# Rounding constant in one operation, conditioner pieces set by step tables, and tile-outer batches in a two-layer FFN kernel

## The chip, the cores and the metric

One core of a Trainium2 chip runs the whole program. The metric is the device time of one execution in microseconds (us). TensorE (PE) multiplies and transposes, VectorE (DVE), ScalarE (ACT) and GpSimd (POOL) work elementwise, and SyncE (SP) issues every DMA. Each engine runs its own instructions in order and waits on semaphores for the others.

## The reference

Two layers over x of shape 4 x 512 x 512. Each layer first conditions x with a side input f (scans along the tokens in both directions), then applies a feed-forward net and adds the result to x.

```python
def cond(r, k, v, w, u, time_emb):            # k = v = f
    tf = sigmoid(sum(time_emb, -1)); decay = exp(-exp(w)) * (0.5 + 0.5 * tf)
    ek = exp(minimum(k, 30.0)); ekv = ek * v
    # a = a * decay + ekv_t, b = b * decay + ek_t, forward (nf, df) and backward (nb, db)
    euk = exp(minimum(u + k, 30.0))
    num = nf + nb - ekv + euk * v
    den = df + db - ek + euk
    return sigmoid(r) * (num / maximum(den, 1e-8)) * (0.8 + 0.2 * tf)

def mx(t):                                    # blocks of 32 along the last dimension
    s = maximum(max(abs(blocks)) / 448, 1e-30)
    return fp8_e4m3(blocks / s) * s
y = cond(x, f, f, w0, u0, c)                  # layer 0
h = silu(mx(y) @ mx(gate_w).T) * (mx(y) @ mx(up_w).T)
x = x + mx(h) @ mx(down_w).T
y = cond(x, f, f, w1, u1, c)                  # layer 1: 8 experts of rank 128, top 2
x = x + sum_e combine[:, e] * (y @ Wa[e] @ Wb[e])
```

The gate and up weights are 2048 x 512, the down weight is 512 x 2048.

## The kernel before

**Units.** Layer 0 is a list of 128 units, each one tile of 128 x 512 that goes through the fp8 rounding: 48 weight tiles "w", 16 tiles of conditioned input "y" (batch, token tile) and 64 tiles of hidden activations "h" (batch, quarter q of the 2048 hidden columns, token tile i). `unit_order` lists them: 12 weight tiles and the 4 y tiles of batch 0, then for each batch the h tiles with q outer and i inner. In batch 0 three weight tiles of the next quarter stand behind each h tile; in the last quarter of batches 0 to 2 the four y tiles of the next batch stand between the h tiles. Every engine walks this list with an index u; it runs stages of different units in one step.

**One unit.** DVE finds the block maxima (`largest`, L925; for an h tile first the product of silu and the up bank, L917), their scales (L933) and reciprocals (L938). POOL divides (`normalise`, L461). ACT makes the rounding constant in two operations, an fp8 number `rc` (L597) and from it a float constant (L604). In units before batch 1 the constant lies in SBUF (`rr`), later in PSUM (`ps_t`). Two units later DVE adds the constant (`round_up`, L900) and subtracts it (`round_off`, L906), and POOL multiplies the scale back (`dequantise`, L467). Weight tiles are then transposed by PE into `ps_t` (L1150) and evicted as a high half by ACT (L583) and a low half by DVE (L892); the next tile's transposes wait for that eviction, since there is one bank. y and h tiles are split by ACT (L591) and POOL (L472) and transposed by a DMA.

**Products.** `split_product` (L1143) is 12 matmuls of 512 columns for each of gate, up and down. The down product of an h tile stands four steps behind it and adds to one PSUM bank for each token tile, `ps_o[i]`, over the four quarters. `sum_x1` (L944) adds the banks to x at the end of a batch, four times.

**Conditioner.** Each batch has 4 chunks of 128 channels. PE transposes f and x into `ps_m`, ACT copies (L561) and takes exponentials (L569, L570) and tanh (L565), DVE limits `ek` (L858) and runs four scans (L814, L824, L826, L840) with one-column products for the start value of the backward scans (L816, L828), a maximum with 1e-8 (L842) and some products. POOL forms ek\*f (L479), limits `eu` (L488) and forms eu\*f (L494). ACT takes 1/den as exp(-ln) (L576, L578). `conditioner_steps` places the stages of a chunk on steps. y tiles (L620 evicts them on ACT) also go through `ps_m`.

**Layer 1** (`experts` on each engine) repeats over 4 batches: first product (L1143 into `ps_gate` or `ps_up`), scaling (L1026), split (L672, L498), second product (L1282), with the next batch's conditioner beside it. Batches 1 and 2 are a hardware loop (`Fori`). Between the layers stand the split of Wa and Wb (L624, L949), the split of y (L641, L962) and the router (L980 to L1014).

## Time and profile before

| | |
|---|---|
| time, median of 3 runs | 1191.8 us (1191.02 to 1192.14) |
| the profiled execution, own time | 1193.73 us |
| its span | 1191.9 us |
| PE / DVE / ACT / POOL busy | 869.2 / 920.2 / 551.7 / 655.9 us |
| mean granted clock of PE | 0.895 |

The profiled execution stands 1.9 us above the median, and 1.8 us of it lie outside the span. The stages, read from the first product on DVE and from the gate products: 0 to 119 us the first 16 units, 119 to 388 us twelve h tiles of batch 0 with their weight tiles, 388 to 448 us the end of batch 0, 448 to 852 us batches 1 to 3, 852 to 884 us the turn to layer 1, and 884 to 1192 us layer 1. No engine is busy for the whole span, so a stage is read by what its engines wait for.

### The profile page before, as it was taken

The numbers are of one execution on the slowest core, as the hardware profiler recorded it, in microseconds if no ns is written. First come the engines' busy times: TensorE is split into PE (matmuls) and PEld (weight loads), VectorE is DVE, ScalarE is ACT, GpSimd is POOL, SyncE is SP. The second block draws the span as 40 slices with busy tenths as digits, with TensorE's granted clock in tenths as the row PEclk, the third lists the DMA queues.
The fourth block names the chain that finished last, engine by engine and source line by source line (L and its number), as shares of the span: only waits on it lengthen the run. The fifth ranks groups of instructions, "written<-read, shape, count | busy, mean of one in ns | idle before, by whom it ended". The sixth has DMA issues, their size and how long they took to land.

```text
span 1191.9 us, 11754 instructions
## 1 busy us (share of the span) xinstructions
PE 869.2 (73%) x3720; PEld 392.1 (33%) x3720; DVE 920.2 (77%) x1359; ACT 551.7 (46%) x827; POOL 655.9 (55%) x493
## 2 busy tenths in 40 slices
PE   1214364746648778999699997899977886886887
PEld 1112222322323334444344443444323232232333
DVE  6997989898876788886887868888689679589431
ACT  5445545463553545536544464444544343442411
POOL 4556757575655755666556665667625336244211
PEclk9999777877868889999899998999988888888889
DMA  5121212111112112341122311223451011010010
GB/s 168 35 82 47 57 47 59 45 53 45 45 55 87 36 30 69 71 106 45 26 71 71 105 43 31 71 71 81 108 174 71 1 71 71 1 70 0 0 71 35
DMA packets 111768, 72.29 MB, mean 61 GB/s; under 512 B 88544, under 2 KB 92640, under 8 KB 110176
## 3 DMA queue, kind: packets, MB, share of 16 engines
q1 hardware_dynamic: 111712, 71.61, 21.0%
q8 instruction: 27, 0.44, 0.1%
q14 instruction: 29, 0.24, 0.1%
HBM read 42.23 MB, written 8.39 MB: 42 GB/s over the span
## 4 chain that ended last, share of the span: by engine, by line
PE 36%; DVE 24%; issue 16%; POOL 15%; ACT 7%; DMA 1%; DVEq 0%; SPq 0%; POOLq 0%; ACTq 0%
PE ps_gate L1143 10%; PE ps_up L1143 10%; PE ps_o L1143 9%; POOL qp L461 5%; POOL split L472 4%; POOL qp L467 3%; PE ps_o L1282 3%; DVE fwd_d L814 2%; DVE amax L925 2%; DVE qp L900 2%; DVE wg L865 1%; DVE qp L906 1%; DVE src L917 1%; PE ps_t L1150 1%; POOL ekv L479 1%
## 5 line engine op out<-in xcount | busy, mean ns | idle before, releaser
L461 POOL TENSOR_TENSOR qp<-src,rinv 128x512 f32<-128x512 f32 x128 | 183.9, 1437 | 140.0 <-DVE rinv L938 140.0
L467 POOL TENSOR_TENSOR qp<-qp,scale 128x512 f32<-128x512 f32 x128 | 135.4, 1058 | 183.8 <-DVE qp L906 182.5
L1143 PE MATMUL ps_gate<-wg,yT 128*128 128x512 f16 x768 | 204.4, 423 | 21.1 <-ACT silu L613 17.6
L1143 PE MATMUL ps_up<-wu,yT 128*128 128x512 f16 x768 | 182.8, 389 | 0.4 <-DVE src L917 0.4
L1150 PE MATMUL ps_t<-ident,qp 128*128 128x128 f32 x192 | 43.4, 368 | 181.1 <-POOL qp L467 143.8
L472 POOL TENSOR_TENSOR split<-qp,split 128x512 f16<-128x512 f32 x80 | 127.6, 1596 | 2.3 <-ACT split L591 2.3
L1143 PEld LDWEIGHTS ps_gate<-wg,yT 128*128 128x128 f16 x768 | 81.6, 107 | 126.4 <-issue 38.6
L925 DVE TENSOR_REDUCE amax<-src 128x16 f32<-128x512 f32 x128 | 87.3, 682 | 44.8 <-ACT src L620 42.6
L1143 PEld LDWEIGHTS ps_up<-wu,yT 128*128 128x128 f16 x768 | 77.2, 101 | 91.3 <-issue 9.9
L498 POOL TENSOR_TENSOR wd<-qp,wd 128x512 f16<-128x512 f32 x32 | 43.5, 1362 | 115.2 <-ACT wd L672 115.2
L597 ACT ACTIVATE rc<-qp 128x512 fp8e5<-128x512 f32 x128 | 80.1, 626 | 43.8 <-POOL qp L461 43.0
L1143 PE MATMUL ps_o<-wd,rr 128*128 128x512 f16 x384 | 92.8, 394 | 3.3 <-DMA rr<-split 3.3
L1150 PEld LDWEIGHTS ps_t<-ident,qp 128*128 128x128 f32 x192 | 29.3, 185 | 198.0 <-POOL qp L467 154.5
L1282 PE MATMUL ps_o<-wu,wd 128*128 128x512 f16 x384 | 88.0, 380 | 2.0 <-ACT cmbT L645 2.0
L1143 PE MATMUL ps_o<-wd,hT 128*128 128x512 f16 x384 | 88.1, 379 | 0.0
L591 ACT ACTIVATE split<-qp 128x512 f16<-128x512 f32 x80 | 50.2, 627 | 79.2 <-POOL qp L467 79.2
L604 ACT ACTIVATE ps_t<-rc,nleast 128x512 f32<-128x512 fp8e5 x56 | 38.7, 692 | 101.0 <-DVE qp L906 99.8
L1143 PE MATMUL ps_gate<-yT,wg 128*128 128x512 f16 x192 | 57.9, 465 | 31.4 <-DVE qp L1026 31.4
L917 DVE SCALAR_TENSOR_TENSOR src<-ps_up,silu 128x512 f32<-128x512 f32 x64 | 43.9, 686 | 42.0 <-PE ps_up L1143 40.4
L906 DVE SCALAR_TENSOR_TENSOR qp<-rr,qp 128x512 f32<-128x512 f32 x72 | 74.4, 1033 | 0.8
L1143 PE MATMUL ps_up<-yT,wg 128*128 128x512 f16 x192 | 58.6, 469 | 10.9 <-DVE qp L1026 10.9
L900 DVE SCALAR_TENSOR_TENSOR qp<-rr,qp 128x512 f32<-128x512 f32 x72 | 63.0, 875 | 3.8 <-ACT rr L604 3.7
(168 smaller groups left out, 1608.9 us busy)
## 6 DMA issues: line engine op xcount, KB each, us to landing
f_nat<-in_fside_BxSxS_dram SPq DMA_DIRECT2D x8, 1024.0 KB, 6.0
src<-in_L_ffn_gate_w_dram SPq DMA_DIRECT2D x16, 256.0 KB, 2.6
x_nat<-in_x_dram SPq DMA_DIRECT2D x4, 1024.0 KB, 8.7
x_res<-in_x_dram SPq DMA_DIRECT2D x4, 1024.0 KB, 6.0
src<-in_L_ffn_up_w_dram SPq DMA_DIRECT2D x16, 256.0 KB, 2.6
src<-in_L_ffn_down_w_dram SPq DMA_DIRECT2D x16, 256.0 KB, 3.0
x_dram<-x_res SPq DMA_DIRECT2D x4, 1024.0 KB, 4.2
x_nat<-x_dram SPq DMA_DIRECT2D x4, 1024.0 KB, 7.4
```

Source lines behind the costliest of these rows:

```text
L461: nc.gpsimd.tensor_tensor(blocks(qp[:, u % 4, :]), blocks(src[:, u % 4, :]), spread(rinv[:, u % 4, :]), ALU.mult).then_inc(s_qp, 1)
L467: nc.gpsimd.tensor_tensor(at, at, spread(scale[:, u % 4, :]), ALU.mult).then_inc(s_deq, 1)
L472: nc.gpsimd.tensor_tensor(split[:, n % 2, 1, :], qp[:, u % 4, :], split[:, n % 2, 0, :], ALU.subtract).then_inc(s_lo, 1)
L591: nc.scalar.activation(split[:, n % 2, 0, :], qp[:, u % 4, :], ACT.Copy).then_inc(s_hi, 1)
L597: nc.scalar.activation(rc[:, u % 2, :], qp[:, u % 4, :], ACT.Abs, scale=0.9375 / DOWN20, saturate=False).then_inc(s_rc, 1)
L900: v.scalar_tensor_tensor(out=q, in0=constant_of(u), scalar=LEAST, in1=q, op0=ALU.add, op1=ALU.add).then_inc(s_qt, 1)
L906: v.scalar_tensor_tensor(out=q, in0=constant_of(u), scalar=LEAST, in1=q, op0=ALU.add, op1=ALU.subtract).then_inc(s_nq, 1)
L917: v.scalar_tensor_tensor(out=src[:, u % 4, :], in0=ps_up[:, :], scalar=-(2.0 ** (KH - KY - KW)), in1=silu[:, g % 2, :], op0=ALU.mult, op1= ...
L925: v.tensor_reduce(amax[:, u % 2, :], blocks(src[:, u % 4, :]), AX.X, ALU.max, apply_absolute_value=True).then_inc(s_amax, 1)
L1143: ins = t.matmul(bank_, lhs(a, k), rhs(c, k), start=first and k == 0 and n == 0, stop=last and k == nk - 1 and n == 2)
L1150: ins = t.transpose(bank_[:, P * i:P * i + P], tile, ident[:, :])
L1282: ins = t.matmul(ps_o[i][:, :], mT[:, a, e % 4, P * i:P * i + P], wb[:, c, e, :], start=e == 0 and n == 0, stop=e == NE - 1 and n == 2)
```

## The change

- **Rounding constant.** ACT makes it with one operation (absolute value times a factor) straight into a PSUM bank, `ps_o[2]` or `ps_o[3]` in turn, for every unit. The lower bound moves into DVE's two operations (max in place of add). `rc` and `rr` are gone.
- **Two accumulators.** The down products use `ps_o[0]` and `ps_o[1]` in turn, by group. In batch 0 a group is one h tile, so `sum_x1` runs for each of the 16; in batches 1 and 2 it is the four quarters of a tile; in batch 3 two quarters. There are 32 sums in place of 16.
- **Order.** Batches 1 and 2 run tiles outside and quarters inside, batch 3 the same for quarters 0 and 1 and then 2 and 3. Each y tile stands six h tiles ahead of its first use (`LEAD`). A second buffer `y_two` holds the next batch's y.
- **Transposes.** All PE transposes take `ps_t` and `ps_m` in turn (`turn`, `bank_free`). The low half of the weights stays on DVE, and moves ahead of `round_off`.
- **Conditioner.** ACT forms the two start values (`cond_ini`) in layer 0. DVE limits `ek` and `eu` together, POOL no longer does. The maximum with 1e-8 moves to ACT (`Relu`, in `inverse_of`) and into DVE's first product in `quotient`. A table of exp and ln is loaded by hand in each step that has a stage "ft" or "ln". Lags of the stages change, and f, x are evicted one step after their transposes.
- **Others.** x and x1 move by tile in place of by batch, `split` has three buffers, Wa is loaded into `wd`, the loops of layer 1 are unrolled, and the router comes after the last down product.

The code is cut to its core:

```diff
+def step_order():
+    steps = [(0, q, i) for q in range(4) for i in range(4)]
+    for b in (1, 2):
+        steps += [(b, q, i) for i in range(4) for q in range(4)]
+    for pair in ((0, 1), (2, 3)):
+        steps += [(3, q, i) for i in range(4) for q in pair]
+    return steps
...
-    begins += [[starts[b] - 4 + 4 * c for c in range(4)] for b in range(1, 4)]
+    starts += [[begins[b] - 8 + 4 * c for c in range(4)] for b in range(1, 4)]
+    after = [(0, 1, 1, 2, 1, 1, 2, 2, 3), (0, 1, 1, 2, 3, 4, 5, 12, 13)] + [(0, 1, 1, 2, 2, 3, 4, 4, 5)] * 3
...
-            return rr[:, u % 2, :] if u < STARTS[1] else ps_t[:, :]
+            return ps_o[2 + u % 2][:, :]
...
             def round_constant(u):
                 act.wait_ge(s_qp, u + 1)
-                nc.scalar.activation(rc[:, u % 2, :], qp[:, u % 4, :], ACT.Abs, scale=0.9375 / DOWN20,
-                                     saturate=False).then_inc(s_rc, 1)
-                act.wait_ge(s_rc, u + 1)
...
-                nc.scalar.activation(constant_of(u), rc[:, u % 2, :], ACT.Relu, scale=1.125, bias=nleast[:, 0:1])\
-                    .then_inc(s_rr, 1)
+                nc.scalar.activation(constant_of(u), qp[:, u % 4, :], ACT.Abs, scale=1.0 / DOWN20 - 1.0).then_inc(s_rc, 1)
...
                 v.scalar_tensor_tensor(out=q, in0=constant_of(u), scalar=LEAST, in1=q,
-                                       op0=ALU.add, op1=ALU.add).then_inc(s_qt, 1)
+                                       op0=ALU.max, op1=ALU.add).then_inc(s_qt, 1)
...
+            def inverse_of(j, e):
+                nc.scalar.activation(rd[:, :], e, ACT.Relu, bias=tiny[:, 0:1]).then_inc(s_ln, 1)
+                act.wait_ge(s_ln, j * NLN + 1)
+                nc.scalar.activation(rd[:, :], rd[:, :], ACT.Ln, bias=tiny[:, 1:2]).then_inc(s_ln, 1)
+                act.wait_ge(s_ln, j * NLN + 2)
+                nc.scalar.activation(rd[:, :], rd[:, :], ACT.Exp, scale=-1.0).then_inc(s_rd, 1)
+            def cond_ini(layer, j, c, b, which):
+                fwd, after = (fwd_d, 1) if which else (fwd_n, 2)
+                act.wait_ge(s_cd, j * NCD + after)
+                nc.scalar.activation(ini[:, which:which + 1], fwd[:, T - 1:T], ACT.Copy,
+                                     scale=gb[:, layer, c, b:b + 1]).then_inc(s_ini, 1)
...
-                dve.wait_ge(s_ek, j + 1)
-                v.tensor_scalar(e, e, E30, None, ALU.min).then_inc(s_min, 1)
+                dve.wait_ge(s_eu, j + 1)
+                if moe:
+                    e, _, eu_ = chunk_buffers(c, True)
+                    v.tensor_scalar(eu_, eu_, E30, None, ALU.min)
+                    v.tensor_scalar(e, e, E30, None, ALU.min).then_inc(s_min, 1)
+                else:
+                    both = eku[:, c % 2:c % 2 + 2, :]
+                    v.tensor_scalar(both, both, E30, None, ALU.min).then_inc(s_min, 1)
...
+            def bank_free(task):
+                if TURN_OF[task] >= 2:
+                    consumed(TURNED[TURN_OF[task] - 2])
...
+                if g == GROUPS[k][2] and k >= 2:
+                    pe.wait_ge(s_x1, k - 1)
+                split_product(ps_o[k % 2][:, :], lambda a, n: hT[g % 4][:, a, n, :], lambda c, n: wd[:, q, c, n, :],
+                              4, g == GROUPS[k][2], g == GROUPS[k][3], s_down)
```

On PE, from the middle of batch 1's last tiles to the start of batch 2, before (y tiles of batch 2 are the transposes from `y_ch`):

```order
L1143 MATMUL ps_o<-wd,hT 128x512 x12
L1150 MATMUL ps_m<-ident,y_ch 128x128 x4
L1143 MATMUL ps_up<-wu,yT 128x512 x12
L1143 MATMUL ps_o<-wd,hT 128x512 x12
L1143 MATMUL ps_gate<-wg,yT 128x512 x12
L1143 MATMUL ps_o<-wd,rr 128x512 x12
L1150 MATMUL ps_m<-ident,y_ch 128x128 x4
L1143 MATMUL ps_up<-wu,yT 128x512 x12
L1143 MATMUL ps_o<-wd,rr 128x512 x12
L1150 MATMUL ps_m<-ident,f_nat 128x128 x4
L1143 MATMUL ps_gate<-wg,yT 128x512 x12
```

And after the change, where the y tile (`y_two`) goes to one bank and f and x to the other:

```order
L1204 MATMUL ps_gate<-wg,yT 128x512 x12
L1211 MATMUL ps_m<-ident,f_nat 128x128 x4
L1211 MATMUL ps_t<-ident,y_two 128x128 x4
L1204 MATMUL ps_o<-wd,hx 128x512 x12
L1204 MATMUL ps_up<-wu,yT 128x512 x12
L1211 MATMUL ps_m<-ident,x_nat 128x128 x4
L1204 MATMUL ps_gate<-wg,yT 128x512 x12
L1204 MATMUL ps_o<-wd,hx 128x512 x12
L1204 MATMUL ps_up<-wu,yT 128x512 x12
L1204 MATMUL ps_gate<-wg,yT 128x512 x12
```

Before, a y tile stood between almost every two h tiles here; after, four h tiles lie between two y tiles.

On ACT, one chunk of the conditioner in a late batch, before (a steady step is `silu`, `rc`, `ps_t`, `split`):

```order
L561 ACTIVATE fT<-ps_m 128x512
L574 ACT_TABLE_LOAD
L576 ACTIVATE rd<-ek 128x512
L578 ACTIVATE rd<-rd 128x512
L569 ACTIVATE ek<-fT 128x512
L570 ACTIVATE eu<-fT,uv 128x512
L613 ACT_TABLE_LOAD
L613 ACTIVATE silu<-ps_gate 128x512
```

And after, from the tanh step of one chunk to the `ln` step:

```order
L616 ACT_TABLE_LOAD
L616 ACTIVATE th<-ps_t 128x512
L670 ACT_TABLE_LOAD
L670 ACTIVATE silu<-ps_gate 128x512
L677 ACTIVATE src<-ps_m 128x512
L641 ACTIVATE ini<-fwd_d,gb 128x1
L662 ACTIVATE ps_o<-qp 128x512
L655 ACTIVATE split<-qp 128x512
L641 ACTIVATE ini<-fwd_n,gb 128x1
L662 ACTIVATE ps_o<-qp 128x512
L655 ACTIVATE split<-qp 128x512
L670 ACTIVATE silu<-ps_gate 128x512
L796 ACT_TABLE_LOAD
```

The rounding constant shrank from two operations to one, and the table loads grew: in the whole program ACT's list holds 62 of them before and 95 after.

On DVE, one weight unit of batch 0 with a chunk's third stage, before:

```order
L892 SCALAR_TENSOR_TENSOR wg<-ps_t,wg 128x4x128
L938 RECIPROCAL rinv<-scale 128x16
L837 SCALAR_TENSOR_TENSOR fwd_d<-ek,kb,eu 128x512
L840 SCALAR_TENSOR_TENSOR ekv<-dec,ini,fwd_n 128x512
L842 TENSOR_SCALAR ek<-fwd_d 128x512
L847 SCALAR_TENSOR_TENSOR num<-ekv,kb,fT 128x512
L900 SCALAR_TENSOR_TENSOR qp<-rr,qp 128x512
L925 TENSOR_REDUCE amax<-src 128x16
L906 SCALAR_TENSOR_TENSOR qp<-rr,qp 128x512
```

And after:

```order
L971 SCALAR_TENSOR_TENSOR wg<-ps_t,wg 128x4x128
L965 SCALAR_TENSOR_TENSOR qp<-ps_o,qp 128x512
L998 TENSOR_SCALAR scale<-amax 128x16
L1003 RECIPROCAL rinv<-scale 128x16
L898 SCALAR_TENSOR_TENSOR eku<-eku,kb 128x512
L901 SCALAR_TENSOR_TENSOR ekv<-dec,ini,fwd_n 128x512
L906 SCALAR_TENSOR_TENSOR num<-ekv,kb,fT 128x512
```

The constant is read from PSUM, and the separate maximum is gone.

## Rows read from the trace of the kernel before

**Rows 1.** Busy time by stage; columns: window, length, then PE, PEld, DVE, ACT, POOL, clock, DMA.
```profile
0.00:119.00 119.00, 31.36 (x120) 20.39 (x121) 101.20 (x157) 60.71 (x90) 64.72 (x58) 1.00 0.26 83
119.00:388.00 269.00, 153.67 (x645) 75.92 (x644) 230.19 (x356) 134.94 (x203) 168.49 (x126) 0.77 0.19 55
388.00:448.00 60.00, 44.09 (x178) 19.96 (x176) 47.04 (x68) 31.07 (x48) 40.08 (x29) 0.86 0.16 36
448.00:598.00 150.00, 135.60 (x626) 62.99 (x627) 117.54 (x177) 75.92 (x114) 95.51 (x74) 0.97 0.25 64
```

**Rows 2.** DVE's groups, 119 to 388 us: busy us, mean ns | idle before, releaser.
```profile
L906 DVE SCALAR_TENSOR_TENSOR qp<-rr,qp 128x512 f32<-128x512 f32 x50 | 52.3, 1047 | 0.5
L900 DVE SCALAR_TENSOR_TENSOR qp<-rr,qp 128x512 f32<-128x512 f32 x50 | 43.8, 876 | 3.6 <-ACT rr L604 3.4
...
L828 DVE TENSOR_TENSOR ini<-fwd_n,gb 128x1 f32<-128x1 f32 x4 | 4.0, 988 | 0.0
...
L816 DVE TENSOR_TENSOR ini<-fwd_d,gb 128x1 f32<-128x1 f32 x4 | 3.3, 822 | 0.1
...
L842 DVE TENSOR_SCALAR ek<-fwd_d 128x512 f32<-128x512 f32 x4 | 2.5, 623 | 0.0
```

**Rows 3.** DVE's groups, 448 to 598 us.
```profile
L925 DVE TENSOR_REDUCE amax<-src 128x16 f32<-128x512 f32 x21 | 14.4, 686 | 12.9 <-ACT src L620 12.4
L906 DVE SCALAR_TENSOR_TENSOR qp<-ps_t,qp 128x512 f32<-128x512 f32 x20 | 13.8, 691 | 0.7
L900 DVE SCALAR_TENSOR_TENSOR qp<-ps_t,qp 128x512 f32<-128x512 f32 x20 | 13.4, 669 | 0.0
...
L863 DVE TENSOR_TENSOR ek<-ek,rd 128x512 f32<-128x512 f32 x4 | 2.9, 714 | 8.3 <-ACT rd L578 8.3
...
L944 DVE SCALAR_TENSOR_TENSOR x_res<-ps_o,x_res 128x512 f32<-128x512 f32 x4 | 2.5, 629 | 0.0
```

**Rows 4.** PE's weight transposes, 119 to 388 us, in its groups.
```profile
L1150 PE MATMUL ps_t<-ident,qp 128*128 128x128 f32 x144 | 30.5, 350 | 112.4 <-POOL qp L467 75.1 <-DVE wg L892 18.8 <-DVE wu L892 12.5
```

**Rows 5.** DVE's groups, 0 to 119 us.
```profile
L900 DVE SCALAR_TENSOR_TENSOR qp<-rr,qp 128x512 f32<-128x512 f32 x15 | 14.6, 974 | 0.3 <-ACT rr L604 0.3
L906 DVE SCALAR_TENSOR_TENSOR qp<-rr,qp 128x512 f32<-128x512 f32 x15 | 13.1, 876 | 0.0
```

**Rows 6.** The chain that ended last, whole span: start, us, what.
```profile
228.32 4.78 PE ps_gate L1143 x12
...
480.19 2.59 PE ps_gate L1143 x12
...
913.78 2.21 DVE fwd_d L814
926.52 2.21 DVE fwd_d L814
...
1070.98 2.30 DVE fwd_d L814
1084.02 2.29 DVE fwd_d L814
```

**Rows 7.** The same chain, 605 to 650 us.
```profile
619.73 1.28 ACT L613
621.01 0.01 issue
621.02 0.60 ACT silu L613
```

**Rows 8.** DVE in order of time, 1070 to 1083 us: start, us, instruction.
```profile
1073.87 1.21 DVE L824 TENSOR_TENSOR_SCAN fwd_n<-dec,ekv 128x512 f32<-128x512 f32 x1
```

**Rows 9.** POOL in order of time, 1040 to 1083 us.
```profile
1073.32 1.49 POOL L488 TENSOR_SCALAR src<-src 128x512 f32<-128x512 f32 x1
```

**Rows 10.** All engines in order of time, 836 to 895 us.
```profile
851.56 0.69 DVE L917 SCALAR_TENSOR_TENSOR src<-ps_up,silu 128x512 f32<-128x512 f32 x1 [1.48 <-PE ps_up L1143]
...
864.20 2.29 DVE L962 SCALAR_TENSOR_TENSOR yT<-y_ch,yT 128x2048 f16<-128x2048 f32 x1 [1.86 <-ACT yT L641]
...
884.40 0.69 DVE L1026 SCALAR_TENSOR_TENSOR qp<-ps_gate,silu 128x512 f32<-128x512 f32 x1 [1.89 <-ACT silu L664]
```

620 lines of the change are left out of this document (315 added, 305 removed).

## The prediction

> **What bounds the kernel now.** I read the busy time by stage first. In the first 119 us DVE is busy for 101.2 us, from 119 to 388 us for 230.2 of 269, while PE stands at 153.7 with a granted clock of 0.77 [rows 1]. So DVE leads there. In batch 1 (448 to 598 us) PE leads with 135.6 of 150 us and DVE has 117.5; batch 2 reads the same [rows 1]. Then the groups of DVE with the idle time before them. In batch 0 the two rounding operations take 52.3 and 43.8 us for 50 units, 1.05 and 0.88 us each with the constant in SBUF; with it in PSUM the same two take 0.69 and 0.67 [rows 2, 3]. In batch 1 DVE waits 12.4 us for the evictions of the four y tiles and 8.3 us for the reciprocals from ACT [rows 3]. The chain shows twelve matmuls in 2.59 us at the high clock level (2.4 GHz) and in 4.78 us near the low one (1.2 GHz) [rows 6]. A steady h tile needs three such groups, 7.8 us; where the y tiles stand between h tiles, at each batch's end, the excess over that is the 14.4 us that PE idles in a batch [rows 1].
>
> **Batch 0, 119 to 388 us.** Rounding: 50 units times (1.047 + 0.876) is 96.1 us; with PSUM constants 50 times (0.691 + 0.669) is 68.0, so DVE loses 28.1 us [rows 2, 3]. Four conditioner chunks lose two one-column products and the maximum, 0.99 + 0.82 + 0.62 = 2.43 us each, 9.7 together [rows 2]. The limit of `ek` now covers twice the columns; nearest is the one-input maximum at 0.62, so it costs between 0 and 0.62 more, and I take 0.3, 1.2 for four [rows 2]. New are sums: 11 of the 16 of batch 0 fall here, at 0.63 us, +6.9 [rows 3]. Net -29.8 us on the engine that leads. DVE's idle time is 38.8 us here [rows 1]. The wait for the SBUF constant, 3.4 us, goes, since one ACT operation is left of two [rows 2]. PE's waits for the single transpose bank, 18.8 + 12.5 us, go with the second bank, but they lay beside DVE's work [rows 4]. A faster DVE meets PE's products sooner, so I let 5 us of idle time go and keep the rest: -35. Bounds: -12 (PE at the low level holds the pace, below) and -50 (half of the other idle time goes too).
>
> **Start, 0 to 119 us.** Rounding 14.6 + 13.1 = 27.7 us becomes 15 x 1.36 = 20.4, -7.3 [rows 3, 5]. Four chunks give 4 x (2.43 - 0.3) = -8.5 by the rates above. Against it stands ACT: the reciprocal gets a third operation of about 0.6 us (the silu copy of the same size takes 0.60) and a table load of 1.28 us comes in front of the next exponentials [rows 7]; DVE waits for these before it can limit the next chunk. Two or three chunks times 1.9 us is +5. Sum -11, bounds -5 and -16.
>
> **End of batch 0, 388 to 448 us.** 60 us with PE busy for 44 and DVE for 47 [rows 1]. Four y tiles stood here; after, two do, and the other two come one by one inside batch 1. I take -8, half of PE's idle time; bounds 0 and -13.
>
> **Batches 1 and 2, 448 to 749 us.** PE's work does not change, 135.6 us a batch. DVE falls from 117.5 by 4 x 2.13 to 109 [rows 1, 2]. ACT evicts a y tile a step earlier, and a reciprocal has a step more, so the 12.4 and 8.3 us of waits go [rows 3]. What is late next is a step with a y tile: DVE then has two units and two conditioner stages, some 12 us against 8.4 of PE. PE can run ahead by about two groups (5.2 us), so most of it hides. I leave 4 us of idle time a batch: 14.4 - 4 = 10.4, -21 for two. Bounds 0 (ACT, below) and -28. Batch 3 gets one y tile at its start and four more sums: +1. SP's DMAs: residuals now go out tile by tile behind the transposes of each step; a step is 7.8 us and no engine waits for them before the next batch's sums. I cost them at nothing; if that cover fails, SP's transposes come late and the down products wait, 0 to +5.
>
> **Turn to layer 1.** From the last product to the first scaling in layer 1 are 32.8 us [rows 10]. The last sums and the router now come after the last down product, and the low half of y (2.29 us) too [rows 10], while three sums behind the router (1.9 us) leave and the constant's chain is 0.7 us shorter. +4, bounds -3 and +10.
>
> **Layer 1.** POOL no longer limits `eu`, DVE does (a one-input operation) and drops the maximum (one too): no net work on DVE, and POOL was not the last. While that POOL operation ran (1073.32 to 1074.81), a scan of 512 columns on DVE took 1.21 us, where scans of the same size in this stage take up to 2.3, so it was not held up and freeing POOL gives little: 0.3 us times 12 chunks [rows 6, 8, 9]. Unrolling: chunks start 13.04 us apart in the loop and 12.74 outside it [rows 6], -0.3 for 8 chunks. Together -6 us, bounds 0 and -12.
>
> *What the notes say.* The Trainium skill, page SBUF — State Buffer, section Who interferes with whom, says that a DVE instruction with two SBUF inputs contends with a GpSimd instruction that reads SBUF, and that the later one blocks fully. The rounding rows agree; the scan in rows 8 does not, and by the rule the limit's removal would give its whole length. That is a rival below.
>
> **Sum.** -35 - 11 - 8 - 21 + 1 + 4 - 6 = -76 us. The profiled execution took 1193.7 us, so 1117.7; it stands 1.9 above the median, and on the median's scale the forecast is 1191.8 - 76 = **1116 us**.
>
> **Rivals.**
> 1. *ACT holds the late batches.* Its list grows from 62 to 95 table loads of 1.28 us, +42 us of work [rows 7]. In the step with tanh two of them stand before silu, and one-column operations (`cond_ini`) wait for DVE's scans with everything of the next step queued behind them. From a rounding step of DVE: constant, split, load, tanh, load, silu is about 3.2 + 2 x (1.28 + 0.6) = 7.0 us, just under PE's 7.8. If it is over, the 29 us from 388 to 749 are lost: 1145. For it speaks how near the two are, against it that ACT is busy for only 75.9 of 150 us [rows 1]. The Trainium skill, ScalarE: Activation LUTs, section What ACT_TABLE_LOAD costs, adds a drain of 1.38 us to each load. Here silu starts 0.01 us after the load, so the trace does not show it; by the page the step would take 9.8 us, and 12 chunks would lose 24 us.
> 2. *PE's clock holds batch 0.* Per four units PE has three groups and 12 transposes. At 4.78 us a group and 1.1 us for four transposes that is 17.6 us, plus hand-overs to ACT, against DVE's (230.2 - 29.8)/12 = 16.7. Then batch 0 gains 12 instead of 35: 1139. For: the clock of 0.77 and the single step of slack between transposes and low half. Against: less idle time holds the clock up, and the chain shows 2.59 us groups there too [rows 6]. Rivals 1 and 2 together: 1168.
> 3. *The port rule holds.* 20 limits of POOL (8 before batch 1, 12 in layer 1) times 1.49 us are 30, of which 4 are counted: 1090.
> 4. *Idle time goes altogether*: batch 0 at -50, late batches at -28, layer 1 at -12: about 1085.
> 5. *The rounding doesn't quicken*, since `qp` still is in SBUF: -35 lost, 1151. Rows 3 speak against it.
> 6. *Slower.* The same ACT waits come in three steps of each chunk (two start values, ln), 16 chunks, 48 places. The turning point is 76/48 = 1.6 us at each place; at 2 us the result is 1116 + 96 = 1212. That needs ACT to be last in nearly every step, against a busy share near half.
>
> **Numbers.** Forecast 48% (1100 to 1133), rival 1 15%, 2 12%, both 3%, 3 7%, 4 6%, 5 4%, slower 5%. The range 1088 to 1155 leaves out the slower case, the double one and some tails. About 0.2% (2.4 us) is what a measurement can tell from no change; only a narrow strip between the cases falls there, 1%. Slower by more 5%, faster 94%.
>
> **What would show it.** Rounding operations at 0.67 to 0.69 us in batch 0; h tiles with three weight tiles every 19 to 20 us (22.4 before); batches 1 and 2 at 138 to 142 us with no wait for the y evictions; the turn at about 37 us; chunks in layer 1 at 12.4 us. Wrong would be: PE waiting for silu in late batches with ACT's chain through table loads (rival 1), a clock under 0.77 with DVE's low half waiting for ACT in batch 0 (rival 2), or scans in layer 1 that got shorter by a microsecond (rival 3).

## The result and the profile after

The changed kernel takes 1165.86 us (median of 4 runs, 1164.83 to 1166.37) against 1191.97 for the kernel before on the same chip: ratio 0.9778, 95% interval 0.9761 to 0.9795. It is 26.1 us faster, where 76 were forecast; the time lies outside the range of 1088 to 1155. Its profiled execution has a span of 1163.1 us, 28.8 less than before. One of the four executions of e11 below took 1740.63 us, far from the other three (1159.19 to 1160.33), and is left out of its ratio. By stage, measured between the same products on DVE (L979 and L1091 now, L917 and L1026 before):

| stage | before | after | change | forecast |
|---|---|---|---|---|
| start, to the first product | 119.3 | 125.4 | +6.1 | -11 |
| batch 0, first 13 h tiles | 268.6 | 257.6 | -11.0 | -35 |
| end of batch 0, batches 1 and 2 | 344.2 | 315.0 | -29.2 | -29 |
| batch 3 | 119.4 | 116.0 | -3.4 | +1 |
| turn to layer 1 | 32.8 | 45.3 | +12.5 | +4 |
| layer 1 | 307.5 | 303.7 | -3.8 | -6 |

How well a stage repeats can be read from the runs further down that leave it alone: the start reads 125.0 to 125.5 us, the thirteen tiles 257.6 to 259.6, the turn 43.6 to 45.5, layer 1 303.0 to 304.9.

Three stages carry the whole miss: the start by 17 us, batch 0 by 24, the turn by 8.5. The busy time by stage, columns as in [rows 1]:

```profile
0.00:125.00 125.00, 30.06 (x116) 20.08 (x116) 94.83 (x145) 59.52 (x89) 51.84 (x52) 1.00 0.26 78
125.00:383.00 258.00, 158.73 (x651) 79.29 (x652) 213.22 (x359) 108.36 (x175) 150.38 (x126) 0.77 0.20 57
...
413.00:552.00 139.00, 130.25 (x615) 60.95 (x614) 118.83 (x167) 77.11 (x115) 92.30 (x69) 0.99 0.30 78
```

From 125 to 383 us DVE did get lighter, 213.2 us against 230.2 [rows 1], though by 17.0 us and not by the 29.8 of the forecast, and it now idles for 44.8 us against 38.8. DVE's groups of that stretch show where it waits:

```profile
L965 DVE SCALAR_TENSOR_TENSOR qp<-ps_o,qp 128x512 f32<-128x512 f32 x50 | 34.0, 680 | 0.0
...
L959 DVE SCALAR_TENSOR_TENSOR qp<-ps_o,qp 128x512 f32<-128x512 f32 x51 | 33.6, 660 | 5.2 <-ACT ps_o L662 5.2
...
L971 DVE SCALAR_TENSOR_TENSOR wu<-ps_m,wu 128x512 f16<-128x512 f32 x7 | 4.8, 686 | 5.0 <-ACT wu L647 5.0
L971 DVE SCALAR_TENSOR_TENSOR wg<-ps_m,wg 128x512 f16<-128x512 f32 x7 | 4.8, 686 | 7.3 <-ACT wg L647 7.3
...
L971 DVE SCALAR_TENSOR_TENSOR wd<-ps_m,wd 128x512 f16<-128x512 f32 x6 | 4.1, 687 | 12.1 <-ACT wd L647 12.1
L971 DVE SCALAR_TENSOR_TENSOR wd<-ps_t,wd 128x512 f16<-128x512 f32 x6 | 4.1, 683 | 4.0 <-ACT wd L647 4.0
...
L971 DVE SCALAR_TENSOR_TENSOR wg<-ps_t,wg 128x512 f16<-128x512 f32 x5 | 3.4, 685 | 4.4 <-ACT wg L647 4.4
L971 DVE SCALAR_TENSOR_TENSOR wu<-ps_t,wu 128x512 f16<-128x512 f32 x5 | 3.4, 684 | 3.1 <-ACT wu L647 3.1
```

The rounding is what the forecast said: 0.68 and 0.66 us in place of 1.05 and 0.88 [rows 2]. But the low half (L971) waits for ACT's high half (L647) for 35.9 us over 36 weight tiles; before, the same wait was 17.0 us. The longest is worth reading in order of time, first ACT, then DVE:

```profile
189.85 0.60 ACT L670 ACTIVATE silu<-ps_gate 128x512 f32<-128x512 f32 x1 [3.36 <-PE ps_gate L1204]
190.47 1.28 ACT L796 ACT_TABLE_LOAD   x1
191.77 0.72 ACT L625 ACTIVATE rd<-eku,tiny 128x512 f32<-128x512 f32 x1
192.52 0.72 ACT L627 ACTIVATE rd<-rd,tiny 128x512 f32<-128x512 f32 x1
193.27 0.63 ACT L629 ACTIVATE rd<-rd 128x512 f32<-128x512 f32 x1
193.81 0.61 ACT L620 ACTIVATE eku<-fT 128x512 f32<-128x512 f32 x1
194.33 0.71 ACT L621 ACTIVATE eku<-fT,uv 128x512 f32<-128x512 f32 x1
194.94 0.58 ACT L647 ACTIVATE wd<-ps_m 128x512 f16<-128x512 f32 x1
```

```profile
187.76 0.67 DVE L990 TENSOR_REDUCE amax<-src 128x16 f32<-128x512 f32 x1
195.55 0.69 DVE L971 SCALAR_TENSOR_TENSOR wd<-ps_m,wd 128x512 f16<-128x512 f32 x1 [7.12 <-ACT wd L647]
196.16 0.68 DVE L965 SCALAR_TENSOR_TENSOR qp<-ps_o,qp 128x512 f32<-128x512 f32 x1
```

ACT's high half stands behind ACT's whole list of the step before, and since the change DVE's low half stands *ahead* of the second rounding operation (L965). Of this wait of 7.12 us the first 1.4 are ACT's own wait for PE's gate product, the rest is its list. So the rounding, and with it POOL's multiplication and PE's next transposes, wait for the exponentials of a conditioner chunk. Before, the low half (L892) stood behind the scales, after the rounding.

In the start DVE's operations of a chunk got longer, not shorter:

```profile
L901 DVE TENSOR_TENSOR_SCAN ekv<-dec,ini,fwd_n 128x512 f32<-128x512 f32 x4 | 8.3, 2066 | 0.0
...
L935 DVE SCALAR_TENSOR_TENSOR y_two<-num,ncb,eku 128x512 f32<-128x512 f32 x4 | 5.6, 1412 | 0.1
...
L898 DVE SCALAR_TENSOR_TENSOR eku<-eku,kb 128x512 f32<-128x512 f32 x4 | 5.6, 1389 | 0.0
...
L922 DVE TENSOR_SCALAR eku<-eku 128x1024 f32<-128x1024 f32 x4 | 2.9, 719 | 7.1 <-ACT eku L621 7.1
```

The scan (L901) took 1.28 us before, the last product of the quotient (L935) 0.92, the product with k (L898) 0.75. And in batch 1 the two waits of [rows 3] went as forecast, the wait for the y evictions from 12.4 to 3.3 us and that for the reciprocals from 8.3 to nothing; DVE now waits for PE there:

```profile
L990 DVE TENSOR_REDUCE amax<-src 128x16 f32<-128x512 f32 x20 | 13.5, 675 | 3.3 <-ACT src L677 3.3
L979 DVE SCALAR_TENSOR_TENSOR src<-ps_up,silu 128x512 f32<-128x512 f32 x16 | 10.9, 683 | 14.7 <-PE ps_up L1204 12.7 <-ACT silu L670 2.0
...
L927 DVE SCALAR_TENSOR_TENSOR eku<-eku,rd 128x512 f32<-128x512 f32 x4 | 6.3, 1586 | 0.0
```

Batch 2 (552 to 698 us) is less clean. The reciprocals cost nothing there either, but DVE still waits 8.8 us for the y evictions, and PE 5.3 us for silu (6.4 before):

```profile
L990 DVE TENSOR_REDUCE amax<-src 128x16 f32<-128x512 f32 x22 | 14.9, 677 | 8.8 <-ACT src L677 8.8
```

```profile
L1204 PE MATMUL ps_gate<-wg,yT 128*128 128x512 f16 x204 | 46.9, 379 | 5.3 <-ACT silu L670 5.3
```

The chain of waits at the turn, from the last split on:

```profile
825.63 5.83 DMA hx<-split
...
831.50 8.16 PE ps_o L1204 x24
839.68 0.69 DVE x_res L1009
840.38 2.20 DVE yT L1027
842.57 2.27 DVE wu L1014 x2
844.85 0.08 DVE ssq L1045
...
850.80 2.37 DVE wu L1014 x2
```

The last split, its DMA, two down products and the last sum stand in one line, and the split of y and the router come behind it. PE had idled 6.8 us before the two products, and they took 8.2 us, where one product takes 2.59 at the high clock level [rows 6]. Before, they lay beside the router.

### The profile page after: what moved, and what is told of

It reads as the page before. It is cut to its first block, busy times and chain, and to the rows that moved or that the text cites. A ratio compares the mean times of both kernels' runs of the same rounds, so it can differ in the third digit from the quotient of the medians.

```text
span 1163.1 us, 11373 instructions
## 1 busy us (share of the span) xinstructions
PE 861.0 (74%) x3720; PEld 391.3 (34%) x3720; DVE 888.6 (76%) x1316; ACT 530.3 (46%) x802; POOL 581.8 (50%) x453
## 4 chain that ended last, share of the span: by engine, by line
DVE 33%; PE 29%; issue 17%; POOL 12%; ACT 6%; DMA 1%; SPq 0%; DVEq 0%; POOLq 0%; ACTq 0%
PE ps_gate L1204 8%; PE ps_up L1204 8%; PE ps_o L1204 6%; POOL qp L525 5%; POOL qp L531 4%; PE ps_o L1342 3%; DVE fwd_d L872 3%; DVE ekv L901 2%; DVE fwd_n L883 2%; POOL split L536 2%; DVE amax L990 2%; DVE qp L965 2%; DVE scale L998 2%; DVE qp L959 2%; DVE y_two L935 2%
## 5 line engine op out<-in xcount | busy, mean ns | idle before, releaser
L525 POOL TENSOR_TENSOR qp<-src,rinv 128x512 f32<-128x512 f32 x128 | 167.9, 1312 | 43.8 <-DVE rinv L1003 43.8
L1204 PE MATMUL ps_o<-wd,hx 128*128 128x512 f16 x768 | 178.9, 383 | 7.3 <-DMA hx<-split 7.2
L1204 PE MATMUL ps_up<-wu,yT 128*128 128x512 f16 x768 | 179.8, 385 | 4.6 <-DVE src L979 4.6
L536 POOL TENSOR_TENSOR split<-qp,split 128x512 f16<-128x512 f32 x80 | 122.5, 1532 | 1.5 <-ACT split L655 1.5
L1282 PE MATMUL ps_t<-ident,qp 128*128 128x128 f32 x104 | 24.7, 382 | 114.1 <-POOL qp L531 114.1
L1204 PEld LDWEIGHTS ps_o<-wd,hx 128*128 128x128 f16 x768 | 75.5, 99 | 98.7 <-DMA hx<-split 8.6
L959 DVE SCALAR_TENSOR_TENSOR qp<-ps_o,qp 128x512 f32<-128x512 f32 x128 | 84.8, 662 | 5.5 <-ACT ps_o L662 5.5
L965 DVE SCALAR_TENSOR_TENSOR qp<-ps_o,qp 128x512 f32<-128x512 f32 x128 | 87.0, 680 | 0.1
L979 DVE SCALAR_TENSOR_TENSOR src<-ps_up,silu 128x512 f32<-128x512 f32 x64 | 43.7, 683 | 51.6 <-PE ps_up L1204 45.5
L662 ACT ACTIVATE ps_o<-qp 128x512 f32<-128x512 f32 x128 | 76.0, 594 | 11.7 <-POOL qp L525 11.2
L1204 PE MATMUL ps_gate<-yT,wg 128*128 128x512 f16 x192 | 57.3, 461 | 31.1 <-DVE qp L1091 28.5
L543 POOL TENSOR_TENSOR ekv<-wg,wu 128x512 f32<-128x512 f32 x12 | 20.4, 1701 | 118.4 <-DVE wg L919 118.4
L1282 PE MATMUL ps_m<-ident,qp 128*128 128x128 f32 x88 | 19.7, 364 | 64.8 <-POOL qp L531 64.8
```

Source lines behind the costliest of these rows:

```text
L525: nc.gpsimd.tensor_tensor(blocks(qp[:, u % 4, :]), blocks(src[:, u % 4, :]), spread(rinv[:, u % 4, :]), ALU.mult).then_inc(s_qp, 1)
L536: nc.gpsimd.tensor_tensor(split[:, n % 3, 1, :], qp[:, u % 4, :], split[:, n % 3, 0, :], ALU.subtract).then_inc(s_lo, 1)
L662: nc.scalar.activation(constant_of(u), qp[:, u % 4, :], ACT.Abs, scale=1.0 / DOWN20 - 1.0).then_inc(s_rc, 1)
L959: v.scalar_tensor_tensor(out=q, in0=constant_of(u), scalar=LEAST, in1=q, op0=ALU.max, op1=ALU.add).then_inc(s_qt, 1)
L965: v.scalar_tensor_tensor(out=q, in0=constant_of(u), scalar=LEAST, in1=q, op0=ALU.max, op1=ALU.subtract).then_inc(s_nq, 1)
L979: v.scalar_tensor_tensor(out=src[:, u % 4, :], in0=ps_up[:, :], scalar=-(2.0 ** (KH - KY - KW)), in1=silu[:, g % 2, :], op0=ALU.mult, op1= ...
```

## The experiments

Theory: the forecast's savings are real and three *orders* take them back: the place of the low half in batch 0, the start's list of PE and ACT, and the last sum ahead of the router. Rival: the pace of batch 0 is PE's low clock with its hand-overs, and single waits only move. All times stand beside 1165.86 us for the change itself. The kernel before read 1191.9 to 1193.2 us in the four sets, so differences of less than 1.5 us say nothing. The diffs are cut to their core.

### The low half in batch 0

**e1**, a step later, at the head of DVE's step:

```diff
                 live = HALF <= u < NU + HALF
+                if EVICT + 1 <= u < NU + EVICT + 1 and UNITS[u - EVICT - 1][0] == "w":
+                    weight_low(u - EVICT - 1)
                 if live:
                     round_up(u - HALF)
...
-                if EVICT <= u < NU + EVICT and UNITS[u - EVICT][0] == "w":
-                    weight_low(u - EVICT)
```

> One edit to the changed kernel (1165.9 us): DVE forms the low half of a weight tile at the start of the next step, ahead of the next rounding, and not in the step in which ACT evicts the high half. Queue theory: batch 0 gained 11 us and not 35 because DVE waits 35.8 us for ACT's high halves, which stand behind ACT's whole list of the step before (silu, reciprocal, exponentials with a table load). With a step more the wait falls to under 12 us, batch 0's first thirteen h tiles take about 235 us and not 257.6, and the whole 1143 to 1150 us. Pace theory (rival 2 of the prediction): PE's low clock and the hand-overs set the pace, so the same microseconds turn up as DVE's waits for PE's up product, ACT's constants or the transposes, and the whole stays within 3 us of 1165.9.

Measured: 1132.35 us, ratio to before 0.949 (0.9477 to 0.9503). Batch 0's thirteen tiles took 222.1 us in place of 257.6, and the wait for the high half 0.5 us in place of 35.9. The start grew to 127.3. The gain is some 11 us larger than the queue theory's own figure, and it rules the pace theory out.

**e2**, in the same step, but behind the scales, as before the change:

```diff
-                if EVICT <= u < NU + EVICT and UNITS[u - EVICT][0] == "w":
-                    weight_low(u - EVICT)
                 if live:
                     round_off(u - HALF)
...
                     scales(u, unit)
+                if EVICT <= u < NU + EVICT and UNITS[u - EVICT][0] == "w":
+                    weight_low(u - EVICT)
```

> One edit to the changed kernel: the low half stands behind the scales of the same step, as in the kernel before, and no longer ahead of the second rounding operation. It gives ACT 0.7 to 1.7 us more and lets the rounding of a unit end 0.7 us sooner. Queue theory: part of the 35.8 us goes, up to 0.8 us at each of the 36 weight units, 8 to 25 us, so 1141 to 1158 us. Pace theory: within 3 us of 1165.9.

Measured: 1123.65 us, ratio 0.9417 (0.9404 to 0.943). Moving one instruction behind the rounding and the scales gives 42 us, where 8 to 25 were expected, and the whole change is then worth 69. Batch 0 took 224.6 us, the start 119.4. The busy time of the thirteen tiles:

```profile
119.00:344.00 225.00, 147.00 (x652) 73.89 (x652) 207.25 (x360) 108.93 (x175) 148.63 (x126) 0.83 0.23 66
```

The 33 us from 257.6 to 224.6 are 27 of DVE's idle time (44.8 to 17.8, of which 24 are the wait for the high half, 35.9 to 11.9) and 6 of busy time; the start gives 6 us more. PE's clock rose from 0.77 to 0.83 with it. Its weight transposes had waited 100.1 us for POOL's multiplication (55.3 and 44.8 by bank), and now wait 68.2 for it:

```profile
L1282 PE MATMUL ps_m<-ident,qp 128*128 128x128 f32 x80 | 15.6, 327 | 40.8 <-POOL qp L531 33.9 <-DVE wg L971 5.2 <-DVE wu L971 1.8
L1282 PE MATMUL ps_t<-ident,qp 128*128 128x128 f32 x68 | 13.9, 339 | 37.4 <-POOL qp L531 34.3 <-DVE wd L971 3.1
```

**e11** leaves out, in batch 0, the third of the three partial products (low half of the activations), so a product is 8 matmuls and not 12:

```diff
-                    for n, (a, c) in enumerate(((0, 0), (0, 1), (1, 0))):
+                    for n, (a, c) in enumerate(((0, 0), (0, 1), (1, 0))[:parts]):
```

> Base is the changed kernel (1165.9 us). Left out in batch 0: the third of the three partial products (low half of the activations), so PE runs 8 matmuls and not 12 in each gate, up and down product, a third of its work there. Queue theory: batch 0 waits for ACT's order and DVE, so the time falls by under 8 us (PE's part of single hand-overs), over 1157. Pace theory (rival 2): batch 0 follows PE, 4.3 to 4.8 us a product at the low clock, so its 257.6 us fall by 30 us or more, below 1136.

Measured: 1160.2 us, ratio 0.9719 (0.9701 to 0.9737); batch 0 252.6 us against 257.6.

```profile
125.00:378.00 253.00, 130.82 (x500) 65.19 (x500) 214.52 (x360) 109.06 (x175) 150.30 (x126) 0.73 0.21 59
```

PE lost 28 us of work and the stage 5. The clock fell further, to 0.73, with PE busy for 130.8 of 253 us in place of 158.7 of 258. In e2 the clock rose when a wait on DVE went. Together the two runs speak for a low clock that follows from the waits in batch 0 and is not what holds it.

**e10** sizes the forecast's largest term. On e2, the rounding constant lies in SBUF again up to batch 1, in parts of `y_two` that are free then:

```diff
         def constant_of(u):
+            if u < BEGINS[1]:
+                return y_two[:, 1 if u < 18 else 0, 2 + u % 2, :]
             return ps_o[2 + u % 2][:, :]
```

> Base is the kernel with the low half behind the scales (1123.65 us). The rounding constant lies in SBUF again for all units before batch 1, still made by one operation. Forecast's term: the two rounding operations go back from 0.66 and 0.68 to 0.88 to 1.05 us, which is 28 us in batch 0 and 7 in the start, so 1155 to 1162 us. Rival (with the waits gone ACT or PE leads in batch 0 and DVE has slack): under 12 us, so below 1136.

Measured: 1155.21 us, ratio 0.9687 (0.9674 to 0.9701), so the constant in PSUM is worth 31.6 us where 35.4 were forecast: 26.6 of 28.1 in batch 0 (251.2 against 224.6), but only 1.9 of 7.3 in the start; the rest was not placed. The rounding operations went back to 1.09 and 0.84 us from batch 0 on, and in the start only to 0.83 and 0.72 (0.97 and 0.88 in the kernel before [rows 5]). This holds for e2; on the changed kernel itself it was not tried.

### The turn

**e4**: PE runs the last two down products behind the router's transposes, DVE the last sum behind the router.

```diff
-                if u in SUMS:
+                if u in SUMS and SUMS[u] < len(GROUPS) - 1:
                     sum_x1(SUMS[u])
...
             split_b(3)
+            sum_x1(len(GROUPS) - 1)
             experts(0, True)
...
             to_tokens()
+            down(62)
...
             first(0, 0)
+            down(63)
```

> Two moves are undone at the turn to layer 1: PE runs the down products of the last two h tiles behind the router's transposes and behind the first expert's product, and DVE forms the last sum behind the router, as the kernel before does. Queue theory (the turn grew from 32.8 to 45.3 us since DVE stands 14.3 us before the last sum, waiting for a split, its DMA transpose and a slow down product, with the split of y and the router queued behind it): the turn is 33 to 37 us and the whole 1154 to 1158 us. Rival (the turn is the sum of ACT's and DVE's splits and the router, which are the same): the turn stays over 42 us and the whole within 3 us of 1165.9.

Measured: 1164.23 us, ratio 0.976 (0.9747 to 0.9773), turn 43.2 us. The theory failed as put; 33 to 37 us were expected. The chain of waits named a second line, which ends at the same place:

```profile
840.68 2.60 PE ps_o L1205 x12
...
843.31 0.70 DVE x_res L1009
...
844.03 2.32 DMA x_dram<-x_res
...
846.55 5.26 DMA f_nat<-in_fside_BxSxS_dram
...
851.95 1.10 PE ps_t L1212 x4
```

The change also moved a load on SyncE. The kernel before issues the loads of f and x for layer 1's second conditioner ahead of its last store of x1; the changed kernel waits for the end of that store first, and the store waits for the last sum.

**e5** undoes that alone, **e6** both:

```diff
                     b, i = KEEPS[u]
+                    if (b, i) == (NB - 1, NT - 1):
+                        sp.wait_ge(s_lgt, 1)
+                        for n in range(NT):
+                            sp.wait_ge(s_x1out[n], 32)
+                        load_cond(NB + 1, 1, x1_dram)
                     keep_x1(b, i)
...
-            load_cond(NB + 1, 1, x1_dram)
```

> One edit to the changed kernel: SyncE issues the loads of f and x for layer 1's second conditioner ahead of the store of the last tile of x1, and not behind the end of all four stores. In the run with the router ahead of the last sum the chain went: last sum 843.3, store of x1 2.3 us, load of f 5.3 us, transposes of f at 851.95. Load theory: the turn (45.3 us) is held by that load, so it is 3 to 8 us shorter, whole 1158 to 1163 us. Rival: the router and the split of y behind the last sum end at the same time as the load, so the turn stays within 2 us of 45.3.

> The two edits together: the router ahead of the last sum and the last two down products, and the loads ahead of the last store. Load theory: with only one of them undone the other chain still ends at the same time; with both the turn is 33 to 37 us as in the kernel before, whole 1154 to 1158 us. Rival: it stays over 41 us since the splits and POOL's sums of squares set it.

Measured: e5 1165.56 us (0.9768), turn 44.5; e6 1153.89 us (0.967, 0.9657 to 0.9683), turn 33.7. Each edit alone is worth 1.6 us or less, both are worth 12. The chain of e6 has no wait for a down product or a load in it any more:

```profile
828.54 1.81 ACT yT L702
830.37 2.29 DVE yT L1031
832.66 2.27 DVE wu L1018 x2
...
842.04 1.23 DVE wu L1018
843.31 0.67 PE ps_t L1216 x4
```

### The start

**e3** puts the third conditioner stage beside the scans again, in the start only; **e7** is e2 with the same edit:

```diff
-    after = [(0, 1, 1, 2, 1, 1, 2, 2, 3), (0, 1, 1, 2, 3, 4, 5, 12, 13)] + ...
+    after = [(0, 1, 1, 2, 1, 1, 1, 2, 3), (0, 1, 1, 2, 3, 4, 5, 12, 13)] + ...
```

> One number of the step table is undone for the four chunks of the start: the third conditioner stage of DVE (product with k, backward scan, product) stands one step earlier, in the step of the first scans, where POOL has little to do. Port theory (start 6.1 us longer and not 11 shorter, since the time that the rounding gave back was lost by two-input operations beside POOL's): the product falls from 1.39 to 0.75 us, the scan from 2.07 to 1.28, the 0.56 us of idle time before the last product goes, 2.0 us for each chunk, so the start is 6 to 8 us shorter and the whole 1158 to 1160 us. ACT theory (the chain of table load, exponentials and the first maximum paces a chunk): DVE's wait for eku, 7.1 us now, grows by what the operations save, and the whole stays within 2 us of 1165.9.

> Base is the kernel with the low half behind the scales (1123.65 us, start 119.4 us). Added: the third conditioner stage beside the scans in the start. Port theory: the product falls from 1.03 to 0.75, the scan from 2.06 to 1.28 us, 4.3 us in all, and with the low half late DVE no longer waits for it (5.8 us in the run with this stage moved alone): start 113 to 116 us, whole 1118 to 1121. ACT theory: DVE's wait for eku takes all of it again (it grew from 7.1 to 10.9 us in that run), start 118 to 121 us, whole 1122 to 1126.

Measured: e3 1170.28 us (0.9805), start 129.4; e7 1126.67 us (0.9443), start 122.7. In both the product fell to 0.75 us and the scan to 1.28, exactly as the port theory said, and in both the start got *longer*, by 4.0 and 3.4 us: DVE's wait for the exponentials grew from 7.1 to 10.9 us (e3) and 13.1 us (e7), and in e3 the wait for the high halves from 1.5 to 7.3. The port theory had the operations' lengths right and the bound wrong. The ACT theory had the wait right, but expected the gain to be eaten up and not a loss.

**e8** is e7 with f evicted, and its exponentials taken, a step earlier, beside its transposes (third number 0, fourth 1), and **e9** is e8 with PE transposing f and x ahead of the step's weight tile for the first eight steps:

```diff
-                if HALF <= u < NU + HALF and UNITS[u - HALF][0] == "w":
+                parts = HALF <= u < NU + HALF and UNITS[u - HALF][0] == "w"
+                if parts and u >= 8:
                     weight_parts(u - HALF)
                 if u in COND["f"]:
                     j, c = COND["f"][u]
                     cond_f(j * KC + c, c)
...
                     cond_x(j * KC + c, c)
+                if parts and u < 8:
+                    weight_parts(u - HALF)
```

> As the kernel before this one, and the eviction of f with its two exponentials stands a step earlier in the start (beside the transposes of f), tanh beside the transposes of x, as in the kernel before. ACT theory: the wait for eku, 7 to 11 us over four chunks, was the eviction and exponentials standing in the very step in which DVE needs them; it falls to under 4 us and the start to 108 to 112 us, whole 1112 to 1117. Rival (DVE's wait is for POOL and the y evictions, and the start is a chain of transfers): the start stays within 2 us of that of the run without this move.

> As the run with the low half late, the third stage and f early (1135.6 us, start 131.3), and PE transposes f and x ahead of the weight tile of the step in the start, as the kernel before does, and not behind it. PE-order theory: in that run each chunk of 23.7 us went in a ring: PE's transposes of f waited behind those of a weight tile, these for POOL and DVE's rounding, then came eviction, table load, logarithm and exponentials, and only then ACT's high half and DVE's next work. With f ahead of the weights the copy of f needs only the chunk before, the ring opens, a chunk takes 16 to 18 us and the start 106 to 112, the whole 1110 to 1117 us. Rival (ACT's list of load, three reciprocal operations and two exponentials ahead of the high half is what costs, wherever f is transposed): start over 118, whole over 1122.

Measured: e8 1135.63 us (0.952), start 131.3; e9 1120.54 us (0.9389, 0.9376 to 0.9401), start 116.8. e8 is 12 us slower than e2, where 7 to 12 were to be won. Its step table is that of the kernel before, and still each chunk took 23.7 us: PE transposed f behind the weight tile of the step, and so behind that tile's rounding. The kernel before has the two the other way round, and the change swapped them; e9 alone swaps them back and is worth 15.1 us against e8 (14.6 in the start). Yet e9 keeps only 3.1 us over e2 (2.6 in the start), not the 7 or more that I expected; its start of 116.8 us lies between the 106 to 112 of the theory and the 118 of the rival.

Where the rest goes shows in one loop. The copy of the next f (`fT`) waits for the product `num<-ekv,kb,fT` of the chunk before, since there is one buffer. From there a chunk goes over the copy, load and exponentials on ACT to DVE's limit of `eku` (minimum with e^30), then over the quotient to the first scan, and over the scans to the next `num`. The distances between the starts of these instructions, from the second chunk's `num` to the third's:

| | num to limit | to first scan | to next num | loop |
|---|---|---|---|---|
| before | 6.30 | 5.56 | 6.88 | 18.74 |
| change | 4.03 | 6.20 | 9.68 | 19.91 |
| e2 | 4.03 | 6.10 | 9.08 | 19.21 |
| e9 | 7.15 | 6.10 | 5.62 | 18.87 |
| e14 | 6.39 | 6.10 | 5.61 | 18.10 |
| e15 | 7.15 | 5.17 | 6.64 | 18.96 |

The scan part of e9 is 1.26 us shorter than before, and the other two are 0.85 and 0.54 longer: ACT's third reciprocal operation, on which the high half, the low half and with them the limit follow, in the first; the last product of the quotient beside POOL (1.63 us against 0.98) in the second. The next two runs touch one of them each.

**e14** is e9 without the maximum with 1e-8 ahead of the logarithm in the start (one of ACT's three operations is left out):

```diff
-                nc.scalar.activation(rd[:, :], e, ACT.Relu, bias=tiny[:, 0:1]).then_inc(s_ln, 1)
-                act.wait_ge(s_ln, j * NLN + 1)
-                nc.scalar.activation(rd[:, :], rd[:, :], ACT.Ln, bias=tiny[:, 1:2]).then_inc(s_ln, 1)
+                if isinstance(j, int) and j < 4:
+                    nc.scalar.activation(rd[:, :], e, ACT.Ln, bias=tiny[:, 1:2]).then_inc(s_ln, 2)
+                else:
...
```

> Base is the run with f ahead of the weights (1120.54 us, start 116.75). Left out: the maximum with 1e-8 ahead of the logarithm in the start's four chunks, so ACT has two operations for the reciprocal, not three. Ring theory: in the start a chunk goes round in 18.9 us, last product on DVE, copy of f, load, reciprocal, exponentials and high half on ACT (5.7 us, was 4.2), low half, first maximum, products and scans on DVE; what DVE's shorter scan stage gives back (2.5 us a chunk) is taken by ACT's third operation (0.73), the low half (0.6) and slower products (1.2). Then 0.5 us less on ACT at each of three chunks is a start 1.3 to 2.3 us shorter. Rival (DVE is full in the start and ACT has slack): within 0.5 us of 116.75.

Measured: 1118.41 us (0.9378, 0.9365 to 0.9391), start 114.3, 2.4 us less; the first part of the loop lost 0.76 us, about the length of that operation (0.72). The median is 2.1 us below e9's, but the kernel before read 1.2 us lower beside it as well, so it is the trace of the start that shows the gain. ACT is on the loop.

**e15** is e9 with POOL limiting `eu` again in the start:

```diff
                 pool.wait_ge(s_pu, j * NPU + 1)
+                if isinstance(j, int) and j < 4:
+                    pool.wait_ge(s_eu, j + 1)
+                    nc.gpsimd.tensor_scalar(eu_, eu_, E30, None, ALU.min).then_inc(s_lim, 1)
+                    pool.wait_ge(s_lim, j + 1)
...
+                elif j < 4:
+                    v.tensor_scalar(ek[c % 2], ek[c % 2], E30, None, ALU.min).then_inc(s_min, 1)
```

> Same base (1120.54 us, start 116.75). In the start POOL limits the second exponential again, between its two products, and DVE only the first. Port theory: DVE's last product of the quotient then runs beside a one-input operation of POOL and takes 0.98 us as before the change, not 1.41, 1.7 us over four chunks, and since it lies on the ring the start is 1 to 2.5 us shorter though POOL has 4 x 1.8 us more to do. Rival (POOL's extra operation delays its product f times eu, for which DVE's last product waits): the start is 0 to 3 us longer.

Measured: 1120.72 us (0.9404, 0.9391 to 0.9417), start 116.9: nothing. DVE and POOL in order of time, e15:

```profile
55.21 0.98 DVE L942 SCALAR_TENSOR_TENSOR y_two<-num,ncb,eku 128x512 f32<-128x512 f32 x1
56.11 1.21 DVE L875 TENSOR_TENSOR_SCAN fwd_d<-dec,eku 128x512 f32<-128x512 f32 x1
57.25 2.21 DVE L886 TENSOR_TENSOR_SCAN fwd_n<-dec,ekv 128x512 f32<-128x512 f32 x1
```

```profile
54.72 1.80 POOL L550 TENSOR_SCALAR eku<-eku 128x512 f32<-128x512 f32 x1
56.60 1.78 POOL L552 TENSOR_TENSOR fT<-eku,fT 128x512 f32<-128x512 f32 x1
```

The product fell from 1.63 to 0.98 us as expected, beside POOL's one-input limit. But POOL's two-input product now starts 1.8 us later and meets the second scan, which takes 2.21 us and not 1.19. The way to the first scan is 0.93 us shorter, that over the scans 1.02 longer: the contention moved on to a later instruction of the same loop.

### Layer 1, and all together

**e16** is the change with POOL limiting `eu` again in layer 1, ahead of its first product of a chunk, as in the kernel before:

```diff
                     if begun is not None:
+                        limit_eu(begun[0], begun[1])
                         cond_ekv(*begun)
...
-                    v.tensor_scalar(eu_, eu_, E30, None, ALU.min)
                     v.tensor_scalar(e, e, E30, None, ALU.min).then_inc(s_min, 1)
```

> Base is the changed kernel (1165.9 us). In layer 1 POOL limits the second exponential again, as the kernel before, and DVE only the first; nothing else is changed back. The prediction gave this part 0.3 us for each of 12 chunks, so undoing it costs 0 to 4 us: 1166 to 1170. Port theory (rival 3 of the prediction): it costs up to 1.49 us for each of 12 chunks, 18 us: 1175 or more. If DVE's extra one-input operation is the dearer of the two, it is faster by 2 to 6 us: 1160 to 1164.

Measured: 1166.39 us (0.9781, 0.9763 to 0.9798); by the traces layer 1 took 305.5 us against 303.7, just outside the 303.0 to 304.9 of the runs that leave it alone. The forecast's 0.3 us a chunk stands as far as this can tell, and the port rule's 18 us do not.

**e12** is e2 with the two edits of the turn, **e13** is e9 with them.

> Base is the changed kernel, with the three edits that helped: the low half behind the scales (-42.2 us alone), the router ahead of the last sum with the loads ahead of the last store (-12.0 us together). They touch different stages, so they should add: 1165.9 - 42.2 - 12.0 = 1111.7, 1109 to 1114 us. If the time between them is shared (the clock, or DMAs at the turn), it is over 1116.

> All that helped, together: low half behind the scales, the start as the kernel before orders it (third stage beside the scans, f early and ahead of the weights), router ahead of the last sum, loads ahead of the last store. The sum of the parts is 1113.4 (low half and turn together) - 3.1 (start: 1120.5 against 1123.65) = 1110.3, 1108 to 1113 us. If the start's 2.6 us are taken back later it is over 1113.

Measured: e12 1113.41 us (0.9328, 0.9315 to 0.934), e13 1110.2 us (0.9313, 0.9301 to 0.9326). The repairs add up, and e13 beats both kernels: 81.7 us under the kernel before, 55.7 under the change. The stages of e13 are 116.7 us for the start, 223.1 for the thirteen tiles and 33.9 for the turn, the others as in the change.

## Why the prediction was wrong

**Batch 0: the failed step is "A faster DVE meets PE's products sooner, so I let 5 us of idle time go".** The idle time was to fall by 5 us and grew by 6.0, from 38.8 to 44.8; in e2 it falls to 17.8. That is 11 of the 24 us of the miss. The description of the change says that the low half moves up ahead of the second rounding operation, and I gave that no price. It should have had one: an instruction that waits for ACT went ahead of one that waits for nobody, and POOL, PE and ACT's next high half are queued behind that one. Before, 17.0 us of that wait already stood there, behind the rounding. With the place undone the stage gives 44.0 us (268.6 to 224.6), near the lower bound of -50: 22.9 of DVE's busy time and 21.0 of its idle time. I had taken too little idle time for the idea and nothing for the order that spoils it.

The other 13 us of the miss are in the busy time, "Net -29.8": DVE's work fell by 17.0 us only. The named operations came out as priced, the rounding at -28.5, the three that are gone at -9.8, the sums at +6.9. Two things had no term. The conditioner operations that stayed take 9.2 us more over four chunks (59.9 against 50.7); the scan `fwd_n`, for one, takes 1.91 us in place of 1.30. And the limit and three scans of batch 1's first chunk, 6.3 us, now fall into the stage, since a batch's first chunk starts eight units ahead of the batch and not four.

**Rival 2 was wrong in its mechanism.** Half of its sign was seen: the low half waited for ACT, but the clock stood at 0.77 as before and not under it. e11 shows that PE's work is not what holds the stage, and e1 and e2 that the place of the low half is. The half of a sign that two theories share should not have been put down to one.

**The start: the failed step is the sum "-7.3, -8.5, +5".** It took DVE's busy time for the pace, since DVE was busy for 101 of 119 us. But over the chunks a loop through ACT sets it, at 18.7 us before and 18.9 in e9. Only the tail behind the last chunk got shorter: from the last `num` to the first product 39.5 us before and 35.2 in e9. The chunk term (-8.5) was in truth zero or above, and of the rounding's 7.3 us e10 finds 1.9. In the change itself the first `num` comes 5.1 us later, the three loops take 4.0 us more and the tail 2.9 less, which makes the +6.1. Both of ACT's extra parts were seen in the prediction (+5), but as a deduction, not as the bound. The low half (6 us, e2) and the late third stage with the order of f and weights (2.6 us together, e9) come on top.

**The turn: the failed term is +4, which measured +12.5.** That the last sums and router would stand in line was said. What was not priced is the DMA on SyncE: the loads of f and x went behind the last store. The prediction looked at SP's residuals and not at the load next to them. Either line alone gives nearly the same end, so only e6 shows them.

**The late batches: right in sum, -29.2 against -29, and in part by luck.** The forecast held PE's work constant and let 20.8 us of its idle time go in batches 1 and 2. From the fourteenth h tile to the end of batch 2 PE idles 16.3 us less (39.3 to 23.0) and is busy for 12.9 us less (404.9 to 392.0). DVE did not fall to 109 us in batch 1 either, it stands at 118.4. The end of batch 0 gave 13.5 us where 8 were named, batch 1 10.4 as named, batch 2 5.3 (145.7 us, not 138 to 142): both waits went or nearly so in batch 1, while in batch 2 the wait for the y evictions stayed at 8.8 us. Why there, and why batch 3 gave 3.4, was not tried.

**The other rivals.** The late batches refute rival 1: the 29 us that it would have lost came, and PE's wait for silu shrank, in batch 2 from 6.4 to 5.3 us, with 31 more table loads run in the whole trace (64 to 95). In the timeline above the next operation starts at 191.77, 0.02 us behind the end of the load at 191.75, and the load itself 0.02 us behind silu. The Trainium skill, ScalarE: Activation LUTs, section What ACT_TABLE_LOAD costs, adds a drain of 1.38 us to a switch of tables; this trace does not show it. The rounding term measured 31.6 us of 35.4. Layer 1 gave 3.8 of 6 us, inside its bounds, and e16 refutes rival 3 there; in the start the contention it speaks of is real, but e15 shows it handed on. Rivals 4 to 6 did not occur.

## What to carry to other kernels

When a change moves an instruction that waits, price the move even if the instruction is the same: look at what stands right behind it in its queue, and who waits for that. Where stages pass a single buffer round several engines, time the loop from one pass to the next before summing the busiest engine; what one link gives back is won only if no other link grows. When undoing one suspect changes nothing, read the chain again for a second line that ends at the same place, and undo both.
